# Attention scores as row tiles of 32 rows, with the image loop written out and a new order of steps on every engine

**Profile.** The page is one execution under the profiler, slowest core; times in us unless marked ns, Lnnn a source line. Parts: engine busy times, 40 slices in busy tenths (PEclk is TensorE's granted clock), DMA queues, the critical chain, the costliest instruction groups (busy, mean ns, idle before and its releaser), DMA issues. The chain is left out here.

```text
span 1866.8 us, 46387 instructions
## 1 busy us (share of the span) xinstructions
PE 1386.2 (74%) x11735; PEld 1247.9 (67%) x11735; DVE 1337.2 (72%) x4496; ACT 1161.1 (62%) x4619; POOL 1100.4 (59%) x1466
## 2 busy tenths in 40 slices
PE   4876759999999999999999995433334049999600
PEld 3776748998999989898989894433233048888500
DVE  4998937888888888888888886766665513333177
ACT  3566547999999999999999994222111036766400
POOL 2454345656565656565656561487787747777534
PEclk8998968999999999999999998555555569999855
DMA  4101000000000000000000002011111223333276
GB/s 147 60 31 31 1 8 2 1 0 0 0 0 0 0 0 0 0 0 0 0 0 0 0 0 97 18 35 36 37 35 37 61 55 101 102 94 100 69 180 163
DMA packets 70146, 70.10 MB, mean 38 GB/s; under 512 B 12597, under 2 KB 60810, under 8 KB 69952
## 3 DMA queue, kind: packets, MB, share of 16 engines
q1 hardware_dynamic: 46616, 41.57, 8.3%
q0 software_dynamic: 12544, 22.29, 4.0%
q10 hardware_dynamic: 10920, 5.54, 1.2%
HBM read 40.43 MB, written 29.88 MB: 38 GB/s over the span
## 5 line engine op out<-in xcount | busy, mean ns | idle before, releaser
L860 ACT ACTIVATE a_prob<-a_bs,a_nmax 128x169 f32<-128x169 f32 x1408 | 549.1, 436 | 54.6 <-DVE a_nmax L916 54.6
L730 PE MATMUL a_bs<-a_kf,a_qm 128*128 128x169 f32 x2816 | 467.6, 314 | 0.3 <-ACT a_prob L860 0.3
L730 PEld LDWEIGHTS a_bs<-a_kf,a_qm 128*128 128x128 f32 x2816 | 409.0, 190 | 30.4 <-issue 26.9
L949 DVE SCALAR_TENSOR_TENSOR a_att<-a_prob,a_rcp 128x169 f32<-128x169 f32 x704 | 357.6, 560 | 65.1 <-POOL a_prob L674 42.5
L860 ACT ACTIVATION_READ_ACCUMULATOR a_prob<-a_bs,a_nmax 128x1 f32 x1408 | 341.5, 243 | 0.0
L916 DVE TENSOR_REDUCE a_nmax<-a_bs 128x3 f32<-128x507 f32 (+1 forms) x512 | 319.5, 624 | 13.2 <-PE a_bs L730 13.2
L674 POOL TENSOR_SCALAR a_prob<-a_prob,a_rcp 128x169 f32<-128x169 f32 x192 | 76.7, 408 | 347.5 <-DVE a_rcp L929 347.5
L1138 POOL DMA_INDIRECT routed_rows<-r_rows,r_slot x208 | 221.8, 1066 | 72.7 <-issue 71.2
L650 POOL TENSOR_TENSOR a_qm<-a_qf,a_hmask 128x1024 f32<-128x1024 f32 x128 | 253.2, 1978 | 2.5 <-ACT a_qf L834 2.5
L1553 DVE COPY e_wc<-k_weights 128x512 f32 x184 | 80.6, 438 | 197.7 <-PE e_yp L1503 117.4
L1570 POOL DMA_INDIRECT expert_rows<-e_ys,e_xin x184 | 180.6, 981 | 67.6 <-issue 37.4
(11 more groups left out here) (189 smaller groups left out, 2698.1 us busy)
## 6 DMA issues: line engine op xcount, KB each, us to landing
e_xin<-routed_rows SPq DMA_DIRECT2D x184, 64.5 KB, 1.8
c_yin<-expert_rows SPq DMA_DIRECT2D x8, 1352.0 KB
t_raw_p<-in_x_dram SPq DMA_DIRECT2D x16, 338.0 KB
out_dram<-c_res ACTq DMA_DIRECT2D x8, 676.0 KB
t_raw_d<-in_x_dram SPq DMA_DIRECT2D x16, 312.0 KB
k_weights<-in_w_dram SPq DMA_DIRECT2D x1, 4096.0 KB, 12.0
routed_rows<-r_rows,r_slot POOLq DMA_INDIRECT x208, 2.4
expert_rows<-e_ys,e_xin POOLq DMA_INDIRECT x184, 2.2
```

The costliest lines, as they stand in the source:

```text
L730: ins = pe.matmul(bs[n % 4][:, s * NT:(s + 1) * NT], qm[u][:, a, t, :], kf[u][:, a, k0:k0 + NT], start=True, stop=True)
L860: ins = act.activation(prob[:, j, a, s, :], bs[n % 4][:, s * NT:(s + 1) * NT], ACT.Exp, bias=nmax[:, a, t:t + 1], accum_out=rsum[:, a, t:t ...
L949: ins = dve.scalar_tensor_tensor(out=att[:, t // 2, at:at + NT], in0=scaled, scalar=factor, in1=plain, op0=ALU.mult, op1=ALU.add)
```

**Old kernel.**

| what | value |
|---|---|
| median of 3 runs | 1869.47 us (1866.56 to 1872.09) |
| profiled execution: its own time / its span | 1868.82 us / 1866.8 us |
| PE busy over the span | 1386.2 us (74%) |
| DVE busy | 1337.2 us (72%) |
| ACT busy | 1161.1 us (62%) |
| POOL busy | 1100.4 us (59%) |

**Task.**

```python
q1 = heads(x @ Q1_w.T); k1 = heads(x @ K1_w.T + K1_b)
q2 = heads(x @ Q2_w.T); k2 = heads(x @ K2_w.T + K2_b)
v = heads(x @ V_w.T)
a1 = softmax(einsum('bhqd,bhkd->bhqk', q1, k1) / scale)
a2 = softmax(einsum('bhqd,bhkd->bhqk', q2, k2) / scale)
lam = exp(lambda_q1 * lambda_k1) - exp(lambda_q2 * lambda_k2) + 0.2
o = einsum('bhqk,bhkd->bhqd', a1 - lam * a2, v)
```

**Modification.** The scores of the 8 heads' first 128 query rows no longer use a contraction over 128 channels with a mask for each head. GpSimd now makes two copies of the queries, one with the channels of the odd heads zero and one with those of the even heads zero (`qp`), and the product of a head takes the 32 rows (partitions) in which its channels and those of its neighbour lie. The three slots of last rows keep their 128-row products with masks (`qm`). The slots are regrouped: four groups of two units with two slots each, which take their products in turn from two different strips of 32 rows, and a fifth group of two units with three slots. Reciprocals and joins go by three stages of 4, 4 and 3 slots instead of four steps. The image loop is written out for all 64 images, and each engine has a new order of steps. The core of the diff:

```diff
-UNIT = 3
-STEPS = -(-SLOTS // UNIT)
+STAGES = (range(0, 4), range(4, 8), range(8, SLOTS))
+GROUPS = 5
+UNITS = 2 * GROUPS
...
-def slots_of(j):
-    return range(UNIT * j, min(UNIT * j + UNIT, SLOTS))
+def units_of(p):
+    if p == GROUPS - 1:
+        return [(2 * p + a, a, (8, 9, 10)) for a in range(A)]
+    a, j = p % 2, 2 * (p // 2)
+    return [(2 * p + i, a, (2 * (j + i), 2 * (j + i) + 1)) for i in range(2)]
...
+        parity = sb("parity", [128, 2])
-        qm = [sb(f"qm{u}", [128, A, SLOTS, 128]) for u in range(2)]
+        qp = [sb(f"qp{u}", [128, 2, A, KA]) for u in range(2)]
+        qm = [sb(f"qm{u}", [128, A, len(TAILS), 128]) for u in range(2)]
-        prob = sb("prob", [128, STEPS, A, UNIT, NT])
+        prob = sb("prob", [128, A, SLOTS, NT])
...
+        def bank_of(n, u):
+            return bs[(n + UNITS * u) % 4]
...
-            def spread(b, u):
+            def spread(b):
+                if not 0 <= b < B:
+                    return
+                u = b % 2
+                wait_count(pool, s_qe, 1, b, 1)
+                wait_count(pool, s_s, UNITS, b - 2, UNITS)
+                for o in range(2):
+                    ins = pool.tensor_tensor(qp[u][:, o, :, :], qf[u][:, :, 0:KA],
+                                             parity[:, o:o + 1].unsqueeze(2).broadcast_to([128, A, KA]), ALU.mult)
+                ins.then_inc(s_qp, 1)
...
-            def scale_tails(b, j):
-                wait_count(pool, s_fac, STEPS, b, j + 1, met=s_const)
-                for s, t in enumerate(slots_of(j)):
-                    if t >= H:
-                        pool.tensor_scalar(prob[:, j, 1, s, :], prob[:, j, 1, s, :], rcp[:, 1, t:t + 1], 1.0,
-                                           ALU.mult, ALU.mult).then_inc(s_sc, 1)
-            def body(b, i, u):
-                more = not (isinstance(b, int) and b + 2 >= B)
-                scale_tails(b, 2)
-                if more:
-                    fetch(b + 2, u)
-                scale_tails(b, 3)
-                widen(b)
-                if more:
-                    spread(b + 2, u)
-                    wrap(b + 2, u)
-            for b in range(2):
-                fetch(b, b)
-            for b in range(2):
-                spread(b, b)
-                wrap(b, b)
-            rounds(pool, B, 2, 2, body)
+            def scale_tails(b):
+                if not 0 <= b < B:
+                    return
+                wait_count(pool, s_fac, NS, b, NS, met=s_const)
+                for t in STAGES[-1]:
+                    pool.tensor_scalar(prob[:, 1, t, :], prob[:, 1, t, :], rcp[:, 1, t:t + 1], 1.0,
+                                       ALU.mult, ALU.mult).then_inc(s_sc, 1)
+            for b in range(-3, B + 2):
+                widen(b - 1)
+                wrap(b + 1)
+                fetch(b + 3)
+                spread_tails(b + 1)
+                scale_tails(b)
+                spread(b + 2)
...
-            def score(b, u, j):
-                if j == 0:
+            def score(b, p):
+                if not 0 <= b < B:
+                    return
+                u = b % 2
+                if p == 0:
+                    wait_count(pe, s_qp, 1, b, 1)
+                    wait_count(pe, s_kt, 1, b, 1)
+                if p == GROUPS - 1:
                     wait_count(pe, s_qm, 1, b, 1)
-                    wait_count(pe, s_kt, 1, b, 1)
-                for a in range(A):
-                    n = A * j + a
-                    wait_count(pe, s_p, UNITS, b, n - 3)
-                    for s, t in enumerate(slots_of(j)):
+                wait_count(pe, s_p, UNITS, b, 2 * p - 2)
+                pair = units_of(p)
+                for s in range(len(pair[0][2])):
+                    for n, a, slots in pair:
+                        t = slots[s]
                         k0 = 0 if t % 2 else KB
-                        ins = pe.matmul(bs[n % 4][:, s * NT:(s + 1) * NT], qm[u][:, a, t, :], kf[u][:, a, k0:k0 + NT],
-                                        start=True, stop=True)
-                    ins.then_inc(s_s, 1)
-            def turn(b, j):
-                done = min(SLOTS, UNIT * (j + 1))
-                for k in range(FLIPS):
-                    if not UNIT * j < min(2 * k + 2, SLOTS) <= done:
-                        continue
-                    wait_count(pe, s_comb, STEPS, b, j + 1)
+                        if t < H:
+                            strip = slice(32 * (t // 2), 32 * (t // 2) + 32)
+                            q, k = qp[u][strip, t % 2, a, :], kf[u][strip, a, k0:k0 + NT]
+                        else:
+                            q, k = qm[u][:, a, t - H, :], kf[u][:, a, k0:k0 + NT]
+                        ins = pe.matmul(bank_of(n, u)[:, s * NT:(s + 1) * NT], q, k, start=True, stop=True)
+                        if s == len(slots) - 1:
+                            ins.then_inc(s_s, 1)
...
+            for b in range(-1, B + 2):
+                score(b, 0)
+                weigh(b - 2, 2)
+                weigh(b - 2, HP)
+                score(b, 1)
+                turn(b - 1, (0, 1))
+                queries(b + 1)
+                score(b, 2)
+                keys(b + 1)
+                turn(b - 1, (2, 3))
+                score(b, 3)
+                weigh(b - 1, 0)
+                score(b, 4)
+                turn(b - 1, (4, 5))
+                values(b + 1)
...
+            def exps(b, p):
+                if not 0 <= b < B:
+                    return
+                u = b % 2
+                wait_count(act, s_comb, NS, b - 1, p // 2 + 1)
+                for n, a, slots in units_of(p):
                     wait_count(act, s_mx, UNITS, b, n + 1)
-                    for s, t in enumerate(slots_of(j)):
-                        ins = act.activation(prob[:, j, a, s, :], bs[n % 4][:, s * NT:(s + 1) * NT], ACT.Exp,
+                    for s, t in enumerate(slots):
+                        ins = act.activation(prob[:, a, t, :], bank_of(n, u)[:, s * NT:(s + 1) * NT], ACT.Exp,
                                              bias=nmax[:, a, t:t + 1], accum_out=rsum[:, a, t:t + 1])
                     ins.then_inc(s_p, 1)
...
+            for b in range(-2, B + 1):
+                keys(b + 1)
+                evict(b - 1, (2, 3))
+                exps(b, 3)
+                evict(b - 1, (4, 5))
+                exps(b, 4)
+                values(b + 1)
+                exps(b + 1, 0)
+                evict(b, (0, 1))
+                queries(b + 2)
+                exps(b + 1, 1)
+                exps(b + 1, 2)
...
+            dve.tensor_reduce(parity[:, :], hmask[:, :].rearrange("p (h o) -> p o h", o=2), AX.X, ALU.add)\
+                .then_inc(s_par, 1)
...
+            def reduce(b, p):
+                if not 0 <= b < B:
+                    return
+                u = b % 2
+                for n, a, slots in units_of(p):
+                    m = len(slots)
+                    wait_count(dve, s_s, UNITS, b, n + 1)
+                    dve.tensor_reduce(nmax[:, a, slots[0]:slots[-1] + 1],
+                                      bank_of(n, u)[:, 0:m * NT].rearrange("p (s n) -> p s n", n=NT),
+                                      AX.X, ALU.max, negate=True).then_inc(s_mx, 1)
+            def invert(b, q):
+                if not 0 <= b < B:
+                    return
+                cols = slice(STAGES[q][0], STAGES[q][-1] + 1)
+                wait_count(dve, s_p, UNITS, b, min(4 * q + 4, UNITS))
+                if q == 0:
+                    wait_count(dve, s_ix, 1, b - 1, 1)
                 dve.reciprocal(rcp[:, :, cols], rsum[:, :, cols]).then_inc(s_rcp, 1)
-            def times_lambda(b, j):
-                cols = slice(UNIT * j, UNIT * j + len(slots_of(j)))
-                wait_count(dve, s_rcp, STEPS, b, j + 1)
+                wait_count(dve, s_rcp, NS, b, q + 1)
                 dve.tensor_tensor(rcp[:, 1, cols], rcp[:, 1, cols], nlam[:, cols], ALU.mult).then_inc(s_fac, 1)
-            def relate(b, j):
-                lo, hi = UNIT * j, min(UNIT * (j + 1), H)
-                if lo < hi:
-                    wait_count(dve, s_fac, STEPS, b, j + 1)
-                    dve.tensor_tensor(rcp[:, 1, lo:hi], rcp[:, 1, lo:hi], rsum[:, 0, lo:hi], ALU.mult).then_inc(s_rel, 1)
-            def combine(b, j):
-                if j < STEPS - 1:
-                    wait_count(dve, s_rel, STEPS - 1, b, j + 1)
-                wait_count(dve, s_t, FLIPS, b - 1, slots_of(j)[-1] // 2 + 1)
-                for s, t in enumerate(slots_of(j)):
+                if q < NS - 1:
+                    wait_count(dve, s_fac, NS, b, q + 1)
+                    dve.tensor_tensor(rcp[:, 1, cols], rcp[:, 1, cols], rsum[:, 0, cols], ALU.mult).then_inc(s_rel, 1)
...
+            for b in range(-1, B + 1):
+                combine(b - 1, 2)
+                reduce(b, 3)
+                invert(b, 0)
+                reduce(b, 4)
+                combine(b, 0)
+                invert(b, 1)
```

(152 more changed lines are left out.)

**Predicted.** TensorE was taken to bound the attention at 13.33 us an image, then ScalarE at 12.5 us with waits. Saving 0.83 us over 64 images, 53 us, less a microsecond or two of ramp, gave 1817 us, between 1792 and 1860 us.

**Outcome.** Faster: a run takes 4.4% less time than it did.

The changed kernel takes 1788.4 us (median of 4 runs, 1782.66 to 1791.99) against 1869.32 us: a ratio of 0.9561, 95% interval 0.9546 to 0.9576, or 81 us less. Its profiled execution took 1786.85 us, with a span of 1785.0 us.

A forecast was written before the change was run, and what follows sets the result against it.

The forecast's parts named there:

- Two row tiles side by side halve the scores: Attention scores on TensorE: 32 of an image's 44 score records become row tiles, falling from 4.9 to about 2.4 us.
- ScalarE at 12.2 us an image, plus 0.3 us of waits, 12.5 us in all: Attention on ScalarE: unchanged work, 274.06/300 of 13.33 us, plus estimated waits; saves 0.83 us an image, 53 us over 64.
- That ScalarE would be the next limit: Attention: once TensorE's scores shrink, ScalarE sets the image time, at 12.2 us before waits.
- TensorE from 13.33 to 10.9 us: TensorE's time for one attention image, falling to about 10.9 us through the cheaper scores.
- TensorE busy for all 300 us, so 13.33 us is its need: Attention before the change: TensorE, busy throughout the stretch at full clock, bounds an image at 13.33 us.
- A longer ramp returns a microsecond or two: Both ends of the attention: a longer ramp may give back a microsecond or two of the 53 us saved.
- The rival, no side-by-side running and about 1889 us: Scores: TensorE keeps 13.33 us an image, fixed order adds 0.3 us waits, 19 us in all; slower given 0.09.
- the lower clock: TensorE, once it idles: a reduced clock could take back part of the gain; no size given.

**Why the prediction was right in direction and too small.**

The kernel went from 1869.3 to 1788.4 us mainly because two products over 32 rows run side by side on TensorE, worth 50 us; the other 31 us were there already with products over 128 rows, from the new order and groups, the written-out loop and GpSimd's shorter multiply. The row tiles put TensorE below ScalarE, whose own work, 11.98 us an image, then set the attention's time. I had forecast 1817 us, between 1792 and 1860 us: the direction and the chain of reasons held, and the gain of 81 us was 1.5 times the 52 us forecast, just outside the range.

- **Two row tiles side by side halve the scores: right.** Eight records took 0.84 us, against 1.41 us over all 128 rows; after the first, a pair started every 143 ns where a single record had. With the row tiles alone undone the kernel took 1838.7 us, so they are worth 50 us on top of the rest; row tiles without the new order were not run. With 32-row products that all read one strip, eight records took 1.41 us again and the kernel 1890.6 us: the rows left out save nothing, the neighbour does.
- **ScalarE at 12.2 us an image, plus 0.3 us of waits, 12.5 us in all: the step that failed.** It measured 11.98 us, 0.52 us less, and 0.52 us over 64 images is 33 us, more than the whole miss of 29 us. The larger part is the 12.2 us: I had taken ScalarE's busy time under TensorE's limit, 274.06 of 300 us, as the floor of its work. Busy time counts the tail of the last record before each wait, which a following record would cover. From start to start, where no wait lies between, the trace of before shows 0.376 us for an exponential, 0.370 us for a copy out of the transposes, and for all records of an image 11.8 us (an estimate, the sum of these medians). The changed kernel's rows show no idle time of ScalarE, and its starts are 0.2 us an image above that sum; so the estimate of 0.3 us of waits, for which I had no row, was too high as well. In the timeline of before, two copies in front of a wait count 0.99 us; in the changed kernel the next exponential starts 0.74 us after the first of two such copies. The first two lines of each view hold two exponentials, 0.37 us from start to start in both:

```profile
705.40 0.51 ACT L860 ACTIVATE a_prob<-a_bs,a_nmax 128x169 f32<-128x169 f32 x1
705.77 0.51 ACT L860 ACTIVATE a_prob<-a_bs,a_nmax 128x169 f32<-128x169 f32 x1
...
706.15 0.99 ACT L868 ACTIVATE a_flip<-a_bt 128x384 f32<-128x384 f32 x2
707.83 0.40 ACT L860 ACTIVATE a_prob<-a_bs,a_nmax 128x169 f32<-128x169 f32 x1 [0.69 <-DVE a_nmax L916]
```

```profile
708.49 0.65 ACT L892 ACTIVATE a_prob<-a_bs,a_nmax 128x169 f32<-128x169 f32 x1
708.86 0.66 ACT L892 ACTIVATE a_prob<-a_bs,a_nmax 128x169 f32<-128x169 f32 x1
...
709.81 1.15 ACT L902 ACTIVATE a_flip<-a_bt 128x384 f32<-128x384 f32 x2
710.55 0.70 ACT L892 ACTIVATE a_prob<-a_bs,a_nmax 128x169 f32<-128x169 f32 x1
```

- **That ScalarE would be the next limit: right.** With two thirds of the columns of its copies out of the transposes left out, the kernel fell to 1743.9 us (a single run), 11.33 us an image.
- **TensorE from 13.33 to 10.9 us: too low, at no cost.** When it was the limit again, in that same run, it took about 11.3 us. The forecast left out the changes of tile shape. Most of them leave the weight load idle for 0.17 to 0.22 us, some for 0.05 or 0.12 us; of the long ones an image had five before and nine in that run, 0.95 us against 1.72 us. The Trainium skill, TensorEngine Tiling (Array Packing), section Key Properties, says that a change of tiling mode drains TensorE; the gaps of 0.17 to 0.22 us agree.
- **TensorE busy for all 300 us, so 13.33 us is its need: wrong, and not seen ahead.** With products over all 128 rows but the new order, TensorE was again busy for all of the stretch, and an image took 12.82 us. Matmul records reach across the short gaps between products, since their ends are modelled and overlap. The kernel before had five idle times of the weight load in an image where TensorE changes its tile shape, that run four. The new order also does two of the three stretches of value products together, where their records mix: from their start to the next product they take 1.96 us an image, where they took 2.30 us. The whole of the order, loop and GpSimd's work was worth 31 us. The written-out loop alone gave 7 us and the shorter multiply on GpSimd alone 8 us, but in both an image falls from 13.35 to 13.26 us and the same wait of TensorE for its tokens (0.08 us an image) is gone, so the two are mostly one gain. That leaves some 23 us to the order and the groups, which no run took apart. The Trainium skill, Perfetto Trace Analysis, section Identifying the Most-Contended Engine, says that matmul busy share is not a good measure of how near TensorE is to its limit, since pipelined records mislead; the two runs at 100% with 13.33 and 12.82 us an image agree.
- **A longer ramp returns a microsecond or two: a little too low.** 13.35 less 11.98 us over 64 images would be 88 us, and the attention ended 83.6 us earlier, so some 4 us went back.
- **The rival, no side-by-side running and about 1889 us, did not come about.** The run that forced it, with all products of a group from one strip, took 1890.6 us. That it came so near is chance: the loss there was in changes of tile shape (39 us over the run with all rows) and in a longer start at half clock (10 us), and not in the waits that I had named. In the changed kernel the lower clock did not come in the middle of the attention: TensorE was granted full clock at 286 busy us of 300. In the attention's last 16 us it was granted 0.79 of full speed, against 1.00 before.

**What to carry to other kernels.**

When work is taken from the limiting engine, price the next engine by start-to-start times of its rows and not by its busy time, which holds a tail for each wait. Row tiles paid here only with another strip's product beside them, and most changes between tile shapes left TensorE's weight load idle for about 0.2 us, so it is worth trying to put products of one shape together. A TensorE that is busy all of the time in the profile can still have gaps: the idle times of its weight loads show them.

**What the runs showed that I had not expected.**

- Row tiles need not be written in turns. With both products of one strip written ahead of the other strip's, the records still started in pairs, 12 to 15 ns apart, and the kernel took 1784.96 us against 1788.4 us.
- Row tiles without a neighbour were worse than none: 1890.6 us, against 1838.7 us for as many products over all 128 rows.
- Over the first 30 us of the attention the granted clock was 0.56 in that run with one strip and 0.96 in the run with all rows, and its first image was done some 10 us later.
- Writing out the loop of 64 images cost nothing that shows: with it alone the kernel before took 1862.8 us, where the kernel before, run beside it, took 1869.75 us.
